# Two of a block's four inverse loads issued by ScalarE, the other two by SyncE

## The diff under test

`load_inverse` takes the list of the quarters to load. ScalarE gets a copy of it, called after the first operation of the key convolution (`tap(st + 1, "k")`), for quarters 2 and 3; SyncE issues quarters 0 and 1 where it issued all four. Each engine waits for all four stores of the block's V and for the buffer to be free. Block 0 is loaded by SyncE alone, as before.

```diff
+            def load_inverse(b, quads):
+                act.wait_ge(S_["v_out"], 64 * (b + 1))
+                if b >= 2:
+                    act.wait_ge(S_["solved"], CPS * (b - 1))
+                for q in quads:
+                    r = slice(q * B32, (q + 1) * B32)
+                    src = v_dram[b % 2, q * NCH:(q + 1) * NCH, :, :].rearrange("c s t -> s c t")
+                    act.dma_start(VT[r, b % 2, :, r], src).then_inc(S_["vt_in"], 16)
+
             def attention_step(st):
...
                 if ahead:
                     tap(st + 1, "k")
                 if turned:
+                    load_inverse(st - 1, (2, 3))
                     put_z(st, 1)
...
-            def load_inverse(b):
+            def load_inverse(b, quads):
                 sp.wait_ge(S_["v_out"], 64 * (b + 1))
                 if b >= 2:
                     sp.wait_ge(S_["solved"], CPS * (b - 1))
-                for q in range(NQD):
+                for q in quads:
...
                 if turned:
-                    load_inverse(st - 1)
+                    load_inverse(st - 1, (0, 1))
...
-            load_inverse(0)
+            load_inverse(0, range(NQD))
```

## The computation

```python
def _L0_attn_ref(hidden_states, ...):
    mixed = _causal_conv_silu((hidden_states @ W_qkv).transpose(0, 2, 1), conv_w)
    q, k, v = split(mixed); z = hidden_states @ W_z
    def step(S, inp):                       # one token
        qt, kt, vt, gt, bt = inp
        S = S * jnp.exp(gt)[..., None, None]
        v_adj = (vt - jnp.einsum('bhk,bhkv->bhv', kt, S)) * bt[..., None]
        S = S + kt[..., None] * v_adj[..., None, :]
        return (S, jnp.einsum('bhk,bhkv->bhv', qt, S))
    ...
    return (rmsnorm(o) * _silu(z)).reshape(Bb, Tt, VALUE_DIM) @ W_out

xn = _layernorm(x)
s = _L0_attn_ref(xn, ...)
g = _silu(_L0_ffn_ref(xn, ...))             # top 2 of 8 experts
x = x + s * g
```

## Baseline

| what | value |
|---|---|
| median of 3 runs | 2023.52 us (2019.7 to 2023.94) |
| the profiled execution's own time | 2028.57 us |
| its span in the trace | 2026.8 us |
| PE busy | 1956.5 us, 97% of the span |
| DVE busy | 1318.2 us, 65% |
| ACT busy | 915.3 us, 45% |
| POOL busy | 851.1 us, 42% |
| DMA of VT from v_dram, share of the chain that ended last | 2% |

### Profiler output for the unedited kernel

One profiled execution on the slowest core, in us unless ns is written; L12 is line 12 of the kernel. 1 busy time (PEld: TensorE's weight loads), 2 busy tenths in 40 slices (PEclk: granted clock), 3 DMA queues, 4 the chain that ended last, 5 costly groups with the idle time before them and its releaser, 6 DMA issues.

```text
span 2026.8 us, 39342 instructions
## 1 busy us (share of the span) xinstructions
PE 1956.5 (97%) x13642; PEld 1663.8 (82%) x13642; DVE 1318.2 (65%) x2953; ACT 915.3 (45%) x2571; POOL 851.1 (42%) x2221
## 2 busy tenths in 40 slices
PE   5789999999999999999999899999999999999999
PEld 3578888888888888888888788888888888887887
DVE  6777878787878787777876445555555444447442
ACT  4565656465655556555655522222323232324211
POOL 2466767676766676666767310001112011111111
PEclk8999999999999999999999999999999999999999
DMA  4133443544354534444433224333443534303441
GB/s 133 45 84 93 94 99 83 95 82 98 85 109 81 97 83 99 87 98 87 98 80 90 77 60 93 83 84 73 99 90 71 116 83 95 94 4 129 149 156 63
DMA packets 386870, 183.21 MB, mean 90 GB/s; under 512 B 249328, under 2 KB 367984, under 8 KB 384624
## 3 DMA queue, kind: packets, MB, share of 16 engines
q1 hardware_dynamic: 353488, 176.68, 36.9%
q10 hardware_dynamic: 33184, 4.01, 1.3%
HBM read 134.21 MB, written 46.40 MB: 89 GB/s over the span
## 4 chain that ended last, share of the span: by engine, by line
PE 63%; issue 12%; POOL 11%; DVE 6%; DMA 5%; ACT 1%; SPq 1%; ACTq 1%; POOLq 0%; DVEq 0%
PE bank L352 16%; PE bank L354 16%; PE bank L353 16%; POOL V L1808 4%; POOL prod L1806 4%; PE bank L588 2%; PE bank L599 2%; DMA VT<-v_dram 2%; PE bank L615 2%; PE bank L567 2%; PE bank L486 2%; PE bank L577 1%; POOL y_out L1862 1%; DMA A_in<-a_dram 1%; DMA decb<-dec_dram 1%
## 5 line engine op out<-in xcount | busy, mean ns | idle before, releaser
L1806 POOL TENSOR_TENSOR prod<-A_in,V 128x60 f32<-128x60 f32 (+24 forms) x992 | 301.9, 304 | 248.0 <-DMA A_in<-a_dram 177.6
L1808 POOL TENSOR_TENSOR V<-V,prod 128x60 f32<-128x60 f32 (+24 forms) x992 | 312.5, 315 | 77.7
L1138 ACT ACTIVATE hid<-bank,bias 128x512 f32<-128x512 f32 x128 | 88.3, 690 | 455.2 <-PE bank L354 453.4
L1852 POOL TENSOR_TENSOR ffn_w_lo<-ffn_raw,ffn_w_hi 128x1024 fp32r<-128x1024 f32 x32 | 77.9, 2437 | 468.8 <-ACT ffn_w_hi L1128 464.8
L1592 DVE TENSOR_TENSOR h_lo<-hid,h_hi 128x512 fp32r<-128x512 f32 x128 | 91.2, 713 | 265.7 <-ACT h_hi L1145 265.7
L1606 DVE SCALAR_TENSOR_TENSOR gate_acc<-bank,rw,gate_acc 128x512 f32<-128x512 f32 x240 | 177.5, 748 | 58.8 <-PE bank L354 58.8
L352 PE MATMUL bank<-ffn_w_hi,h_hi 128*128 128x512 f32 x512 | 199.3, 389 | 1.2 <-DVE h_lo L1592 1.0
L352 PE MATMUL bank<-xn_hi,ffn_w_hi 128*128 128x512 f32 x512 | 200.3, 391 | 0.0
L354 PE MATMUL bank<-xn_hi,ffn_w_lo 128*128 128x512 f32 x512 | 199.3, 389 | 0.0
L353 PE MATMUL bank<-xn_lo,ffn_w_hi 128*128 128x512 f32 x512 | 199.2, 389 | 0.0
L354 PE MATMUL bank<-ffn_w_hi,h_lo 128*128 128x512 f32 x512 | 199.2, 389 | 0.0
(11 more groups left out here) (226 smaller groups left out, 5058.5 us busy)
## 6 DMA issues: line engine op xcount, KB each, us to landing
E<-eg_dram SPq DMA_DIRECT2D x64, 256.0 KB, 6.4
A_in<-a_dram SPq DMA_DIRECT2D x32, 512.0 KB, 3.9
og_dram<-og SPq DMA_DIRECT2D x64, 256.0 KB, 2.2
ffn_raw<-w SPq DMA_DIRECT2D x32, 512.0 KB, 4.0
og_x<-og_dram SPq DMA_DIRECT2D x256, 64.0 KB, 2.6
ogT_dram<-og_y SPq DMA_DIRECT2D x64, 256.0 KB, 2.4
og_in<-ogT_dram SPq DMA_DIRECT2D x16, 1024.0 KB, 5.2
decb<-dec_dram SPq DMA_DIRECT2D x120, 128.0 KB, 4.1
```

The lines of the kernel that those rows point to most:

```text
L1138: act.activation(hid[:, i % 2, :], bank[i % 4][:, :], ACT.Gelu_apprx_tanh, bias=bias1[:, k, f * NF + ft:f * NF + ft + 1]).then_inc(S_["gel ...
L1806: pool.tensor_tensor(prod[:, 0:m, 0:n], column, V[:, vb, 0:m, j:j + 1].to_broadcast([P, m, n]), MUL).then_inc(S_["product"], 1)
L1808: pool.tensor_tensor(V[:, vb, 0:m, j + 1:B32], V[:, vb, 0:m, j + 1:B32], prod[:, 0:m, 0:n], ADD).then_inc(S_["solve_step"], 1)
L1852: pool.tensor_tensor(fw[m, "lo", n % 2][:, :], raw[:, i % 2, :], fw[m, "hi", n % 2][:, :].bitcast(f32), SUB).then_inc(S_["ffn_lo"], 1)
```

## Timing with the edit

Change in run time: +0.79%.

The changed kernel took 2040.44 us (median of 6 runs, 2037.13 to 2042.17), the kernel before 2023.73 us beside it: ratio 1.0079, 95% interval 1.0064 to 1.0094. The change made the kernel slower by 0.8%, 16.7 us. The profiled execution took 2042.17 us, its span is 2040.2 us against 2026.8 us before. Between the transposes of blocks 1 and 29, read block by block from the traces, 927.2 us became 940.1 us, so nearly all of the 13.4 us of span was lost in the attention.

What follows compares the result with a forecast made beforehand. TensorE was taken to set the pace in most blocks, the inverse's landing in 8; 3 to 7 us gained there, less 1 us for ScalarE, made 4 us less: 2019.5 us, between 2010 and 2027 us.

Steps and rivals of the forecast that it cites:

- SyncE's growth load would start 0.9 us sooner: On SyncE, with two inverse loads left to issue instead of four, the growth load and what follows start 0.9 us sooner.
- what the change removes: In SyncE's issue of the four inverse loads, 1.79 us: SyncE done 0.9 us sooner, last load issued 0.4 us sooner.
- the sum's only gain: In the 8 blocks where VectorE's transpose waits for the inverse: 0.4 to 0.9 us each, 3 to 7 us.
- the last of the four would be issued 0.4 us sooner: ScalarE's two loads, behind the key convolution's first operation, are out by about 632.4, against 632.82 for the last before.
- Two queues may also shorten the landing: For the inverse's four loads, issuing on two queues might also shorten the landing; no size was given.
- only 8 blocks depended on the landing: Over the whole kernel VectorE's transpose waited for the loaded inverse 8 times, for 11.0 us together.
- in the other blocks the load lands with time to spare: In blocks where VectorE's transpose did not wait, the inverse's load was said to land early; no slack was given.
- Its 4.5 us from issue to landing: For the inverse's loads, the median time from issue to landing, given as 4.5 us.
- ScalarE would absorb its work: About 0.9 us of issue in each of 31 blocks, 28 us in all, nearly all falling into ScalarE's idle time.
- The 1 us taken off for what leaks through: 1 us deducted from the gain for ScalarE's added issue work that does not fall into its idle time.
- The way to the other side: Late v_dram stores stall ScalarE; its gate and squares hold up TensorE 0.3 us per block: 2033 us with nothing gained.
- GpSimd's elimination would keep its period: A_in's load, ahead of the inverse's loads on SyncE, is not moved, so GpSimd's elimination keeps its period.

## Review

### Why the prediction was wrong

The main cause: a block's inverse comes back in four loads, the quarters. With only two of them left to issue, SyncE issued the 256 KB growth load that stands behind the quarters (E, for the pair matrices of the next block), and what follows it, 1.0 us sooner (0.89 us instead of 1.92 us after the first quarter). This load and those after it then shared the DMA engines with the quarters. The last quarter landed 8.53 us after the first issue instead of 7.53 us, VectorE's waits for it went from 11.0 us in 8 cases to 25.7 us in 19, and the kernel took 2040.44 us instead of 2023.73 us. With the split kept and the growth load held back by half a microsecond the waits were 11.2 us and the ratio fell from 1.0079 to 1.0022. With no split at all, but the growth load issued ahead of the last two quarters, the waits were 61.9 us and the ratio 1.0252.

Point by point:

- The step that failed: the prediction said that SyncE's growth load would start 0.9 us sooner, which was right, and listed this under what the change removes, at no cost. It was the loss. With the four loads landing later instead of sooner, the sum's only gain, 0.4 to 0.9 us in each of 8 blocks, had the wrong sign.
- That the last of the four would be issued 0.4 us sooner was too little: the four were out 0.91 us after the first issue and not 1.87 us (means of 28 blocks). ScalarE's pair did not come behind the key convolution's first operation; in the step looked at it was issued at 641.57 us, while that operation ran until 641.79 us. "Two queues may also shorten the landing" did not come true either: the loads were priced by their issue alone, and the landing got 1.0 us longer.
- The packet records show what moved beside them. From the first of the four loads' packets to the last landing, packets larger than theirs carried 353 KB in the kernel before, 544 KB in the changed kernel, 406 KB with the growth load half a microsecond later and 730 KB with it ahead of the last two (means of 28 blocks): the more of it, the later the landing. In the changed kernel SyncE's pair was complete 6.75 us after the first issue and ScalarE's, issued at the same time, 7.92 us after it. Half of either pair had moved about equally soon, after 4.53 and 4.58 us; why ScalarE's last packets are the latest is not shown.
- By the Trainium skill, page "DMA: Bandwidth & Descriptors", section "Queues, rings and completion order", every DMA engine takes turns between the queues that have work, a packet at a time. The trace agrees so far as packets of both queues move side by side, as the equal times for the first half show.
- By the Trainium skill, page "DMA: Bandwidth & Descriptors", section "Issuing engines are not separate DMA queues", starting DMAs from several engines saves only the sequencer's time. The trace agrees: the issue of four took 1.87 us on one sequencer and 0.91 us on two, and with SyncE held in both kernels until the four had landed, the split brought the landing from 5.85 to 5.65 us and no more. The last block, which has no growth load behind it, says the same: it landed after 2.59 to 2.98 us in the four traces of kernels that split its loads, and after 3.14 to 3.29 us in the four of kernels that did not.
- That only 8 blocks depended on the landing was true of the kernel before, and misleading. The prediction went on to "in the other blocks the load lands with time to spare". Its 4.5 us from issue to landing is the median of single loads, while the transpose waits for the last of four. Counted from the first issue the last had landed at 7.53 us and was needed at 7.95 us, 0.4 us to spare on average. One microsecond more made it 19 cases instead of 8.
- That ScalarE would absorb its work was right. With ScalarE's waiting and two copies of 0.83 us together put in, and no load moved, the kernel took 2027.37 us against 2026.56 us, ratio 1.0006 (0.9991 to 1.0020). The 1 us taken off for what leaks through was about right: in the changed kernel's two traces TensorE's matmuls waited 1.2 and 1.8 us for ScalarE's gate in blocks 2 to 29, two times each, and before never.
- The way to the other side was named as ScalarE standing still for late stores, at 2033 us. The run with ScalarE's waiting and copies, and no load moved, rules it out as the cause. The time did end on the slower side, by another road.
- That GpSimd's elimination would keep its period held for its length: from the landing of its input to its end 27.9 us against 27.6 us before.

What stays open: the split with the growth load half a microsecond later still costs 0.22% (0.09 to 0.35), though its trace has the waits of before. Its growth load still starts 0.54 us sooner than in the kernel before and its four loads land 0.35 us later, so part of this may be the same cause; the rest may be the hold or ScalarE's pair. No run tells them apart. One trace doesn't settle it either: a kernel whose loads were issued as before had 5.8 us of these waits where the kernel before had 11.0 us.

### What to carry to other kernels

Moving loads off a queue also moves forward whatever stands behind them there. Before shortening a queue, look at the next large transfer in it and ask whether the loads that stay, and those that left, will now share the DMA engines with it; where a small load is awaited, keep large ones behind it, by a wait if need be. Count the slack of all the blocks, not only the blocks that wait already: 0.4 us of mean slack was the warning here.

### What the runs showed of the hardware that was not expected

- A transfer's landing depended far more on what was issued around it than on its queue. The same 128 KB in four loads landed 7.53 us after the first issue with the 256 KB growth load behind them in one queue, 8.53 us with half of them in another queue beside it and 10.18 us with it ahead of half of them. With it held until they had landed, it was 5.85 us on one queue and 5.65 us on two.
- Half a microsecond in the issue of one load (0.89 us to 1.38 us after the first of the four) moved the landing of the others by 0.65 us (8.53 us to 7.88 us) and the kernel's ratio by 0.57 points, about 11 us over its 32 blocks.
- In the kernel with the growth load ahead of the last two quarters TensorE's granted clock was also lower. The windows rows below, first before, then that kernel, give the busy time of PE, PEld, DVE, ACT and POOL with instructions, then granted clock, DMA share and GB/s: 0.98 against 1.00, with 886.06 us of matmul in 933 us against 917.50 us. In that stretch the clock stood at half (1.2 of 2.4 GHz) for 34.1 us in all, against 6.8 us before. So a kernel with more gaps on TensorE also lost some time to the clock.

```profile
142.00:1075.00 933.00, 917.50 (x8505) 806.81 (x8503) 742.11 (x1956) 550.93 (x1867) 629.77 (x1890) 1.00 0.44 91
```

```profile
142.00:1075.00 933.00, 886.06 (x8109) 779.38 (x8108) 706.04 (x1871) 523.35 (x1775) 595.24 (x1799) 0.98 0.40 87
```
